# Scaling by the root and adding beta in one VectorE instruction per block, in a graph layer on one core

## What was changed

The two VectorE instructions of a group, a multiplication over all its blocks by the broadcast reciprocal roots (PSUM to SBUF) and an addition of beta in place, become one instruction for each block: it reads the block's 64 columns from PSUM, multiplies them by that block's reciprocal root, one value per partition given as a pointer to a column, and adds the row of beta. VectorE no longer waits for its own multiplication. The semaphore `s_g` that told TensorE after the multiplication that the PSUM buffer was read goes away; TensorE now waits on `s_u`, which the last block's instruction raises and which the store waits on too.

```diff
@@ semaphores
-        s_g = sem("s_g")
@@ TensorE
             def through_weights(n):
                 if n >= 2:
-                    pe.wait_ge(s_g, n - 1)
+                    pe.wait_ge(s_u, n - 1)
@@ VectorE, norms(n)
                 step(V.reciprocal(rs, st[n % 2][:, 0, 0:w]))
                 if n >= 3:
                     dve.wait_ge(s_hw[n % 3], 16 * (n // 3))
-                u = rowsu[n % 3][:, 0:banks, 0:j, :]
-                by_block = rs.rearrange("p (b j) -> p b j", j=j).unsqueeze(3).broadcast_to([P, banks, j, D])
-                done(V.tensor_tensor(u, g[:, :, :, 0:D], by_block, ALU.mult), s_g, n + 1)
-                flat_u = rowsu[n % 3].rearrange("p b j f -> p (b j) f")[:, 0:w, :]
-                V.tensor_tensor(flat_u, flat_u, over(erow, w), ALU.add).then_inc(s_u, 1)
+                for b in range(w):
+                    ins = V.scalar_tensor_tensor(rowsu[n % 3][:, b // j, b % j, :], g[:, b // j, b % j, 0:D],
+                                                 rs[:, b:b + 1], erow, ALU.mult, ALU.add)
+                ins.then_inc(s_u, 1)
```

## The program it belongs to

```python
x_t = x @ W2.T
er  = ((x * att_r).sum(-1))[dst]
el  = ((concat([x[src], edge_attr]) @ W1.T) * att_l).sum(-1)
e   = leaky_relu(er + el, 0.01)
ex  = exp(e - segment_max(e, dst)[dst])
alpha = ex / segment_sum(ex, dst)[dst]
out = segment_sum(x_t[src] * alpha[:, None], dst) + bias
mu  = out.mean(-1); var = ((out - mu) ** 2).mean(-1)
out = (out - mu) * rsqrt(var + 1e-5) * ln_gamma + ln_beta     # the change is in this line
return layernorm(x + out)
```

## Baseline

| what | value |
| --- | --- |
| median of 3 runs | 986.75 us (983.74 to 986.94) |
| the profiled execution, its span | 988.56 us, 986.6 us |
| busy: VectorE, GpSimd, ScalarE, TensorE matmul | 79%, 66%, 50%, 41% |
| line 1366 (multiply), six-block groups | 64 instructions, 35.7 us busy, 558 ns each |
| line 1368 (add beta), six-block groups | 64 instructions, 35.9 us busy, 561 ns each |
| line 1345 (one-hot), 128 columns | 391 instructions, 107.2 us busy, 364 ns each |
| line 1189 with 64 columns | 6 instructions, 1.3 us busy, 217 ns each |
| line 1366 in the chain that ended last | 2.5% of the span |

### Profiler output for the unedited kernel

How to read it: one execution, slowest core, us unless ns; L and a number is a source line. 1 busy time by engine, 2 the same in 40 slices (tenths; PEclk the granted TensorE clock), 3 DMA queues, 4 the chain that set the end, 5 groups by cost and what they waited for, 6 DMA issues and landing times.

```text
span 986.6 us, 9299 instructions
## 1 busy us (share of the span) xinstructions
PE 401.5 (41%) x2364; PEld 372.2 (38%) x2364; DVE 780.1 (79%) x1683; ACT 495.4 (50%) x1345; POOL 646.7 (66%) x626
## 2 busy tenths in 40 slices
PE   1999798810666666767766763000000000000000
PEld 0978798800555565667755662000000000000000
DVE  7975969289898988988897865057399999999960
ACT  1421332200344444455454542124707999999998
POOL 4777887527777777777777700477778778778400
PEclk9995555555777777877776865555555555555555
DMA  5976348521432322323322310136583886886713
GB/s 193 359 252 238 122 139 282 140 73 39 173 67 59 73 63 64 69 61 68 66 67 61 62 37 19 29 102 220 169 301 89 291 294 241 291 284 251 239 70 139
DMA packets 88702, 144.33 MB, mean 146 GB/s; under 512 B 64220, under 2 KB 65295, under 8 KB 84706
## 3 DMA queue, kind: packets, MB, share of 16 engines
q1 hardware_dynamic: 61956, 85.44, 25.9%
q0 software_dynamic: 23088, 41.91, 15.4%
q10 hardware_dynamic: 3604, 16.38, 4.9%
HBM read 100.85 MB, written 46.03 MB: 149 GB/s over the span
## 4 chain that ended last, share of the span: by engine, by line
DVE 34%; POOL 20%; PE 19%; ACT 11%; issue 10%; DMA 5%; SPq 0%; ACTq 0%; DVEq 0%; POOLq 0%
POOL xs L637 13%; ACT xs L868 9%; PE psA L977 6%; DVE yard L1345 6%; POOL xs L683 6%; PE psG L909 5%; PE psG L988 4%; DVE prod L1189 3%; PE psA L921 3%; DVE elb L1192 3%; DVE yard L1366 2%; DVE st L1353 2%; DVE xs L1443 2%; DVE xs L1445 1%; DMA xs<-slot_rows,qidx 1%
## 5 line engine op out<-in xcount | busy, mean ns | idle before, releaser
L683 POOL DMA_INDIRECT xs<-in_x_dram,srcb x392 | 395.4, 1009 | 135.2 <-issue 125.6
L868 ACT ACTIVATE xs<-xs,arx 128x64 f32<-128x64 f32 (+1 forms) x784 | 262.6, 426 | 23.4 <-DVE arx L1459 23.4
L637 POOL DMA_INDIRECT xs<-slot_rows,qidx x196 | 225.2, 1149 | 64.6 <-issue 59.1
L977 PE MATMUL psA<-yard,xs 128*65 128x128 f32 x784 | 126.3, 320 | 26.8 <-DVE yard L1345 25.7
L977 PEld LDWEIGHTS psA<-yard,xs 128*65 128x65 f32 x784 | 108.6, 165 | 35.0 <-DVE yard L1345 31.7
L988 PE MATMUL psG<-w,yard 65*128 65x129 f32 x784 | 113.5, 301 | 0.0
L909 PEld LDWEIGHTS psG<-att,xs 128*128 128x128 f32 x480 | 108.0, 329 | 9.8 <-ACT xs L735 9.8
L1345 DVE TENSOR_SCALAR yard<-iota,lrb,wb 128x128 f32<-128x128 f32 x392 | 107.5, 364 | 0.5
L988 PEld LDWEIGHTS psG<-w,yard 65*128 65x128 f32 x784 | 107.5, 217 | 0.8
L909 PE MATMUL psG<-att,xs 128*128 128x2 f32 x480 | 101.7, 334 | 8.5 <-ACT xs L735 8.5
L735 ACT COPY xs<-psA 128x512 f32<-128x512 f32 x60 | 34.9, 587 | 97.2 <-PE psA L921 90.3
(11 more groups left out here) (246 smaller groups left out, 591.4 us busy)
## 6 DMA issues: line engine op xcount, KB each, us to landing
home<-in_x_dram SPq DMA_DIRECT2D x13, 1664.0 KB, 11.7
out_dram<-xs SPq DMA_DIRECT2D x13, 1664.0 KB, 6.9
xs<-in_x_dram ACTq DMA_DIRECT2D x17, 768.0 KB, 4.2
slot_rows<-yard SPq DMA_DIRECT2D x64, 192.0 KB
yard<-in_x_dram SPq DMA_DIRECT2D x12, 800.0 KB, 6.9
xs<-in_x_dram,srcb POOLq DMA_INDIRECT x392, 2.5
xs<-slot_rows,qidx POOLq DMA_INDIRECT x196, 4.5
attr_rows<-in_edge_attr_dram SPq DMA_DIRECT2D x1, 3125.0 KB, 13.9
```

Source lines behind the costliest of these rows:

```text
L637: gp.indirect_dma_start(to, None, table, bass.IndirectOffsetOnAxis(ap=numbers, axis=0)).then_inc(s, 16)
L683: gp.indirect_dma_start(xs[:, g % RING, 0:D], None, x[:, :], bass.IndirectOffsetOnAxis(ap=srcb[:, g:g + 1], axis=0)).then_inc(s_gs[c % GS] ...
L868: ins = A.activation(wt[i % WR][0:np_, j, :], wt[i % WR][0:np_, j, :], ACT.Identity, bias=fin[i % 2][0:np_, 2, j:j + 1], scale=fin[i % 2][ ...
L977: ins = T.matmul(psA[0:E1, u % 2, j * BK:(j + 1) * BK], xs[:, (k * EP + b0 + j) % RING, :], hotw[u % 4][:, j, :], start=True, stop=True)
```

## Timing with the edit

Slower: a run takes 0.68% more time than it did.

The changed kernel takes 992.95 us (median of 4 runs, 992.41 to 993.41), the kernel before 986.85 us in the same comparison (4 runs, 983.74 to 987.66). The ratio is 1.0068, with a 95% interval of 1.0045 to 1.009: the change costs 4.4 to 8.9 us.

A forecast was written before the change was run, and what follows sets the result against it. VectorE was taken to set the pace in a steady group. Its loss, 0.5 us for TensorE's later release and the gathers' 0.75 us back were summed to +1 to +3.5 us, likeliest +2.3 us: 989.0 us, between 984.5 and 996.0 us.

The forecast's parts named there:

- What one short instruction takes: VectorE's 64-column pointer instruction: 0.18 to 0.19 us by estimate, 1.1 to 1.15 us for six, against 1.07 us for the pair.
- What a group loses: VectorE in a steady group: six instructions take 0.03 to 0.08 us more than the pair they replace.
- some 43 groups: Groups counted for VectorE's loss, from the multiplication's 2.5% of the chain of waits at 0.57 us each; 1 to 3.5 us.
- The later release of TensorE: TensorE is let go about 0.6 us later in a group; nearly all absorbed, 0.5 us added for the other turns.
- The gathers as a cap on gains: VectorE's wait of 0.75 us for gathered rows at 523.37 us caps a gain and takes 0.75 us off a loss.
- The rival: VectorE's pointer instruction costs 0.25 us whatever its length; 43 groups lose 0.43 us each, 18 us, giving 1005 us.

## Looking back

### Why the prediction held, and which of its terms were too small

The measured 992.95 us lies in the range of 984.5 to 996.0 us, but slower by over 0.3% had a chance of 0.37 only, against 0.53 for a difference within 0.3%. The forecast of 989.0 us was +2.3 us; +6.1 us was measured. The prediction's own sum ended at +3.5 us, so the range held by the margin around the sum and not by the sum; that is luck as far as the size goes. (The sum's terms, 1 to 3.5 us for VectorE, 0.5 us for the later release and -0.75 us for the gathers, make +0.75 to +3.25 us and not +1 to +3.5 us, a small slip beside what was missed.)

The direction and the mechanism were right. The main cause is VectorE's own time: six instructions of 64 columns with a pointer take 1.16 us to the next instruction, the two long ones before, of 384 columns each, took 1.07 us, and VectorE sets the pace of most groups (before the change it had to wait at 21 of the 68 reductions, which add up the squares of the centred rows). A copy of 24 columns that lengthened VectorE's work by 0.08 us a group in the kernel before, and left TensorE's release alone, cost about as much: 991.27 us against 987.14 us, ratio 1.0049 (1.0031 to 1.0067).

- **What one short instruction takes.** It was estimated at 0.18 to 0.19 us, from the one-hot instructions, which read pointers too, less the time of 64 columns. Measured: 0.193 us. With a constant in place of the pointer, which leaves the rows unscaled, and all else equal, it was 0.133 us, so taking the price from an instruction that also reads pointers was the right step. The Trainium skill, page "VectorE: DVE Perf Modes", section on the TRN2 errata, lists 58 cycles plus the columns for an instruction from SBUF and 120 plus the columns for one from PSUM, at 0.96 GHz: by estimate 127 and 192 ns for 64 columns. The second figure agrees with the 193 ns, but not for its reason: reading the same PSUM columns with a constant took 133 ns, near the first. In the kernel before, too, the multiplication from PSUM and the addition from SBUF, both of 384 columns, took 558 and 561 ns. The measurement decides: here it is the pointer that costs, not the PSUM read.
- **What a group loses: the term that was mis-sized.** The sum took 0.03 to 0.08 us for a group; it was 0.09 us. And it counted only some 43 groups, as many as the multiplication's share of 2.5% in the chain that ended last gave. In the two profiles the stage of the groups (from the first round of edge scores to the end of the groups) grew by 4.06 us, which fits all 64 groups of six blocks (5.8 us) less 0.75 us for the gathers, 0.7 us at the reductions and 0.5 us in the four groups of two blocks. The chain names the work that ended last in one execution; to count 43 groups was to take it that the waits in the other 21 would swallow 0.09 us each, 1.9 us in all, and the waits at the reductions gave back 0.7 us. A likely reason, which no run tests by itself, is that what ends these waits hangs on VectorE too: TensorE waited 25.7 us for VectorE's one-hot matrices before the change, so a later VectorE makes the end of the wait later as well.
- **The later release of TensorE.** The forecast gave it 0.5 us. With the release moved behind the addition and nothing else changed, the kernel took 987.35 us against 987.14 us, ratio 0.9999 (0.9985 to 1.0014). That it is nearly all absorbed was right; 0.5 us can't be told from nothing, nor from the 1.08 us by which the stage of the groups was longer in the one profile of that kernel. The group from which it was argued was a poor example, though: its next turn had two blocks only, their matrices were done at 494.37 us (493.78 + 0.59), and TensorE went on at 494.70 us, behind a copy by ScalarE. Products that end at 495.1 us are 0.4 us late there.
- **The gathers as a cap on gains.** This was right and had more weight than it was given. In the changed kernel VectorE's wait of 0.75 us for gathered rows is gone, as forecast. With the pointer left out, VectorE's part became 0.27 us shorter a group than the pair had been, and at that same round VectorE waited 9.88 us for the gathers; another 6.4 us went into longer waits at the reductions. The kernel gained 0.31%, some 3 us, of the 17.3 us that were saved on VectorE.
- **The rival: a pointer instruction costs 0.25 us whatever its length, and the kernel takes 1005 us.** It fell: 0.193 us is less than the 0.25 us of the one-hot instructions with twice the columns.

What stays open: 4.06 us of the loss is seen in the stage of the groups of one profile each, and the interval of the timed runs begins at 4.4 us. How much of it is the later release is not shown, only that by the interval the release alone costs at most 1.4 us. Another 1.0 us lies ahead of the stage in the two profiles, where the kernels do the same work. The stage's first step came at 252.10 us in the kernel before, 253.09 us in the changed one, and at 252.67, 251.13 and 250.05 us in the kernels with the late release, without the pointer and with the copy, so it is put down to no cause. What follows the stage varied less, from 386.9 to 388.0 us over the five profiles, and took longest in the kernel with the copy.

### What to carry to other kernels

Replacing two long instructions by fused ones of 64 columns each is decided by what one short instruction takes. Here six of 0.193 us with a pointer (1.16 us) lost against two long ones (1.07 us together), and six of 0.133 us with a constant (0.80 us), which do not do the same work, were shorter. Price the short instruction from one of the same kind of operands in the same trace, pointer included, and from the distance of consecutive starts, not from its duration (277 ns against 193 ns here). When an engine sets the pace of a stage, count a small cost in every turn first, and then ask which waits give it back: here 64 turns at 0.09 us, 5.8 us, became 4.06 us. Count a saving only until the next supplier, here the gathers, holds the engine up.

### What the runs showed of the hardware that was not expected

A pointer operand of one value per partition cost 0.06 us in each multiply-and-add instruction of VectorE on 64 columns (0.193 us from start to start with it, 0.133 us with a constant). Reading from PSUM cost nothing to speak of beside it: with 384 columns the multiplication from PSUM took 558 ns and the addition from SBUF 561 ns, and the 133 ns from PSUM are about the 0.14 us that a third product of 64 columns, read from SBUF, added behind two long ones. A wait of 6.9 us in total that was put on TensorE, 20 times, by letting it go after the addition instead of after the multiplication, changed the time by less than 1.5 us in either direction; in a steady group VectorE went on from the reduction without a gap, so it did not need there what was delayed.
